# First aggregation of a graph and expert network: mask tiles folded on VectorE, count of 8 blocks

### What is the reference?

```python
def _L0_gnn_ref(cur, incidence_m):
    mask = incidence_m > 0
    head = mask.astype(incidence_m.dtype)
    head = head / jnp.maximum(jnp.sqrt(jnp.sum(head * head, axis=-1, keepdims=True)), EPS)
    inc = incidence_m + head
    edge_fea = inc @ cur
    edge_degree = jnp.sum(inc, axis=-1, keepdims=True)
    return edge_fea / edge_degree

x = x + _L0_gnn_ref(_layernorm(x, axis=-1), adj)
```

### Which lines change?

VectorE adds the upper half of a mask tile's 2048 columns to the lower half, in place and in bf16, and TensorE's count of tiles 2 to 15 then reads 8 blocks of 128 columns where it read 16. Tiles 0 and 1 keep 16. The folds of tiles 2 and 3 stand ahead of VectorE's steps; the fold of tile t+2 stands at the end of its step t. A new semaphore, `mask_folded`, takes the place of `mask_ready` in the counts that read folded tiles. VectorE's loop runs over the steps 8 to 11, where it ran over 8 to 15; the last four steps are written out.

```diff
+            def fold_mask(t, c):
+
+                dve.wait_ge(s["mask_ready"], t + 1)
+                two = mask[:, c % 2, :].rearrange("p (a n) -> p a n", a=2)
+                dve.tensor_tensor(two[:, 0, :], two[:, 0, :], two[:, 1, :], ALU.add).then_inc(s["mask_folded"], 1)
+
             def aggregation_step(t, c, i):
                 heads(t, c % 4, True)
                 finish_rows(t - 2, c % 2)
...
                 normalise_row0(t - 2, c - 2)
                 if c == 5:
                     small_weights()
-
-            sweep(dve, aggregation_step, 2, 8, NT, NT, 4, own, 20)
+                if within(t + 2, NT):
+                    fold_mask(t + 2, c + 2)
+
+            fold_mask(2, 2)
+            fold_mask(3, 3)
+            sweep(dve, aggregation_step, 2, 8, NT - 4, NT, 4, own, 20)
...
             def count(t, half, reused):
 
-                pe.wait_ge(s["mask_ready"], t + 1)
+                blocks = NT // 2 if reused else NT
                 if reused:
+                    pe.wait_ge(s["mask_folded"], t - 1)
                     pe.wait_ge(s["nrm_ready"], t - 1)
-                for j in range(NT):
-                    last = pe.matmul(bank[half][:, 0:P], ones_b[:, :], mask[:, half, j * P:(j + 1) * P], start=(j == 0), stop=(j == NT - 1))
+                else:
+                    pe.wait_ge(s["mask_ready"], t + 1)
+                for j in range(blocks):
+                    last = pe.matmul(bank[half][:, 0:P], ones_b[:, :], mask[:, half, j * P:(j + 1) * P], start=(j == 0), stop=(j == blocks - 1))
                 last.then_inc(s["count_done"], 1)
```

More of the change, by code:

```diff
@@ L250, in build @@
         bank += [banks67[:, 0:512], banks67[:, 512:1024]]
-        names = """b2_in b2_cut_ready b2_stored b2_rows_zero b2_rows_in sign_ready ln0_done y_scaled y_stats_done
+        names = """b2_in b2_cut_ready b2_stored b2_rows_zero b2_rows_in sign_ready ln0_done y_scaled y_stats_done mask_folded
             zeros_ready x0_zeroed const_in consts mask_ready count_done nrm_ready head_ready inc_ready prod_done x1_done vector_link pool_link
```

### Where does the old version spend its time?

How to read it: one execution, slowest core, us unless ns; L and a number is a source line. 1 busy time by engine, 2 the same in 40 slices (tenths; PEclk the granted TensorE clock), 3 DMA queues, 4 the chain that set the end, 5 groups by cost and what they waited for, 6 DMA issues and landing times.

```text
span 712.6 us, 14930 instructions
## 1 busy us (share of the span) xinstructions
PE 644.3 (90%) x3915; PEld 564.8 (79%) x3916; DVE 488.6 (69%) x1324; ACT 330.4 (46%) x691; POOL 320.0 (45%) x466
## 2 busy tenths in 40 slices
PE   1899999999999999979999999999999997999920
PEld 0788788888899999868888888888888886888810
DVE  5788688886555454577588787777767745666657
ACT  5566465512233333238625434444444437687820
POOL 2004688885366556700000355445554435655530
PEclk9999999999999999989999999999999999999975
DMA  9999788992499999482181123222322026443128
GB/s 339 297 262 351 243 259 271 391 399 71 133 334 309 300 296 309 158 293 63 31 320 63 60 97 111 90 74 75 128 86 81 15 81 199 124 123 109 60 89 296
DMA packets 61020, 131.64 MB, mean 185 GB/s; under 512 B 9283, under 2 KB 39255, under 8 KB 54566
## 3 DMA queue, kind: packets, MB, share of 16 engines
q1 hardware_dynamic: 48694, 107.88, 46.3%
q0 software_dynamic: 8016, 16.83, 6.7%
q10 hardware_dynamic: 4256, 6.29, 2.5%
HBM read 88.76 MB, written 45.22 MB: 188 GB/s over the span
## 4 chain that ended last, share of the span: by engine, by line
PE 74%; DVE 10%; issue 4%; POOL 4%; DMA 3%; ACT 2%; SPq 1%; ACTq 0%; POOLq 0%; DVEq 0%
PE bank L1616 14%; PE bank L1611 13%; PE bank L1374 9%; PE bank L1513 8%; PE bank L1674 5%; PE bank L1532 4%; PE bank L1685 3%; PE bank L1507 3%; PE bank L1582 2%; PE bank L1584 2%; PE banks L1447 2%; PE bank L1447 2%; PE bank L1390 1%; DMA w_sb<-pairs_dram 1%; DVE inc_buf L868 1%
## 5 line engine op out<-in xcount | busy, mean ns | idle before, releaser
L460 POOL COPY mx<-mxr 128x2 f32 (+1 forms) x29 | 27.9, 961 | 235.5 <-DVE ixr L913 235.4
L1616 PE MATMUL bank<-rowsP,inc_buf 128*128 128x257 f32 x512 | 116.5, 380 | 0.0
L1611 PE MATMUL bank<-rowsQ,adj_buf 128*128 128x258 f32 x512 | 115.0, 382 | 0.0
L1374 PE MATMUL bank<-rowsP,inc_buf 128*128 128x257 f32 x480 | 112.3, 386 | 0.0
L1611 PEld LDWEIGHTS bank<-rowsQ,adj_buf 128*128 128x128 f32 x512 | 95.5, 189 | 14.0
L1616 PEld LDWEIGHTS bank<-rowsP,inc_buf 128*128 128x128 f32 x512 | 95.6, 189 | 13.6 <-issue 0.2
L1374 PEld LDWEIGHTS bank<-rowsP,inc_buf 128*128 128x128 f32 x480 | 89.8, 192 | 12.1
L478 POOL DMA_INDIRECT x_dram<-xio,slot x64 | 65.8, 1029 | 32.1 <-issue 22.7
L506 POOL DMA_INDIRECT pairs_dram<-slbc,idx_t x64 | 60.2, 940 | 43.4 <-DVE slbc L1043 29.1
L560 POOL DMA_INDIRECT pairs_dram<-slbc,idx_t x39 | 39.6, 1015 | 30.8 <-POOL idx_t L553 14.1
L739 ACT ACTIVATE negs<-negs 128x2048 f32<-128x2048 f32 x16 | 30.6, 1911 | 39.0 <-DVE negs L1224 39.0
(11 more groups left out here) (230 smaller groups left out, 1366.5 us busy)
## 6 DMA issues: line engine op xcount, KB each, us to landing
adj_buf<-in_adjb SPq DMA_DIRECT2D x24, 1024.0 KB, 4.9
x_dram<-rowsQ SPq DMA_DIRECT2D x16, 1028.0 KB
wm<-in_moe SPq DMA_DIRECT2D x32, 384.0 KB, 3.8
w_sb<-in_moe SPq DMA_DIRECT2D x32, 384.0 KB
w_sb<-in_adjb SPq DMA_DIRECT2D x8, 1024.0 KB, 7.6
x_dram<-rowsQ SPq DMA_DIRECT2D x8, 771.0 KB, 13.7
xio<-x_dram SPq DMA_DIRECT2D x64, 96.4 KB, 3.4
adj_buf<-x_dram SPq DMA_DIRECT2D x39, 128.5 KB, 2.1
```

The source lines that it names most:

```text
L1374: last = pe.matmul(bank[2 + half][:, 0:D + 1], inc_buf[:, half, j * P:(j + 1) * P], rowsP[:, j, 0:D + 1], start=(j == 0), stop=(j == NT - 1))
L1611: last = pe.matmul(bank[2 + half][:, 0:DA], adj_buf[:, half, j * P:(j + 1) * P], rowsQ[:, j, 0:DA], start=(j == 0), stop=(j == NT - 1))
L1616: last = pe.matmul(bank[half][:, 0:D + 1], inc_buf[:, half, j * P:(j + 1) * P], rowsP[:, j, 0:D + 1], start=(j == 0), stop=(j == NT - 1))
```

### What were the times without the change?

| | value |
|---|---|
| median of 3 runs | 711.81 us |
| the profiled execution, its own time | 714.34 us |
| its span in the trace | 712.6 us |
| mean granted TensorE clock | 0.972 |
| PE busy, PEld busy | 644.3 us (90%), 564.8 us (79%) |
| DVE busy | 488.6 us (69%) |
| ACT busy, POOL busy | 330.4 us (46%), 320.0 us (45%) |
| chain that ended last, by engine | PE 74%, DVE 10%, issue 4%, POOL 4%, DMA 3%, ACT 2% |

### What did the forecast say?

The prediction took late steps to be bound by a loop of VectorE, GpSimd and TensorE, with TensorE's count on the chain only early. Early gain and late fold cost, -1 and +1.3 us, gave 712.2 us, range 709.8 to 716.5.

### Faster or slower?

Change in run time: +0.48%.

The changed kernel takes 715.13 us, the median of 8 runs (713.70 to 716.90); the kernel before, run beside it, takes 711.97 us (710.51 to 712.97). The ratio is 1.0048, with a 95% interval of 1.0031 to 1.0064: slower by about 3 us. So the two spans, 712.2 and 712.6 us, say nothing of the difference, and the stage must be read step by step.

A forecast was written before the change was run, and what follows sets the result against it.

The forecast's parts named there:

- -1 and +1.3 us: First aggregation: early gain from the shorter count against the fold's cost in late steps; nearly cancelling, to 712.2 us.
- a shorter count gives nothing late in the stage: Late steps of the first aggregation: TensorE waits for GpSimd's pick, so a shorter count only makes it wait earlier.
- the early gain: Early first aggregation: count on the chain, 0.89 us for 16 blocks; halving saves 0.45 us in three or four steps.
- 0.5 us for the folds at the start: Early first aggregation: estimated deduction, since tile 3's fold stands ahead of VectorE's third pair of long operations.
- the length of the fold: VectorE's addition of 1024 elements: guessed at 0.7 us, inside a bound of about 1.15 us.
- that a fold of 0.7 us fits the idle time: VectorE's 0.67 us idle per late step takes the fold but for 0.05 to 0.2 us; ten steps, 0.5 to 2 us.
- the end of the pick behind VectorE's two long operations: Late steps: GpSimd's pick ends behind VectorE's two long operations, so the loop goes VectorE, GpSimd, TensorE.
- the range: Whole kernel: 709.8 to 716.5 us; faster by over 0.2% 0.15, within 0.2% 0.50, slower by over 0.2% 0.35.
- a fold of 1.15 us: Strongest way to a slower kernel: VectorE ends every step 0.5 us late, ten times, giving 716 us.

### Why was the prediction right in its range and wrong about the fold?

The changed kernel is slower by 0.48% (0.31% to 0.64%), measured at 715.13 us. The forecast was 712.2 us, no difference, within 709.8 to 716.5. (Its terms, -1 and +1.3 us on 711.81, add up to 712.1.) The main cause is that the fold holds up GpSimd, whose result TensorE waits for: GpSimd's cast takes 0.66 us instead of 0.18 under the fold, and a late step of the stage takes 8.95 to 9.00 us on average instead of 8.70.

**Right: a shorter count gives nothing late in the stage.** The prediction read this from one step of the kernel before that has no count and lasts 8.73 us all the same, because TensorE then waits for the choice of experts (the pick) that GpSimd makes. With the count halved and no fold at all, the late steps stayed at 8.71 us (8.70 before), TensorE waited about 0.4 us for the pick in each (2.7 us in seven), and the kernel's ratio was 0.999 (0.9973 to 1.0007).

**Right in sign, too large, and eaten by the fold: the early gain.** The prediction counted 1.3 to 1.8 us, less 0.5 us for the folds at the start. With the count halved alone the stretch from the second to the sixth pair of VectorE's long operations (the two passes of 2.29 us that make a tile's weights) took 31.42 us instead of 32.31, a gain of 0.9 us, of which 0.45 us were left at the end of the stage. In the changed kernel the stretch took 32.41 and 32.94 us in two traces: nothing is left. Statistics of the fold's length at its place, which let GpSimd's cast run, took 32.40 us; so early the gain goes even where the cast is not held. With the first two folds taken out the stretch took 31.97 us, but the kernel's ratio was 1.0043, so the start is not where most of the time goes.

**Right: the length of the fold.** Guessed at 0.7 us, it lasts 0.68 us.

**Wrong: that a fold of 0.7 us fits the idle time.** This is the step that failed. It priced the fold by VectorE's idle time alone, 0.67 us a step, and so at 0.05 to 0.2 us a step. In the late steps VectorE did keep up: it still idled 0.29 or 0.83 us before its first long operation. What the fold takes away is GpSimd's time to make the pick. The prediction had itself placed the end of the pick behind VectorE's two long operations, but did not ask what one more operation on VectorE does to the same pick. GpSimd's cast, which took 0.18 us, lasts 0.66 us when it starts under the fold; its compare then misses the gap ahead of the two long operations, and each of these lets go of only one instruction of the chain. The pick comes 0.5 us later in every second step (5.33 us after VectorE's first long operation began, 4.79 before), TensorE waits up to 0.9 us for it, and steps of 8.73 and 9.27 us take turns: 8.95 to 9.00 us on average against 8.70.

**Partly luck: the range.** Its upper end stood on a fold of 1.15 us that would make VectorE 0.5 us late in every step. Neither happened; a wait for GpSimd of about the same size, in every second step, took its place.

**The main cause, shown.** The operation at the fold's place was replaced by two others of the same length, with the count of 8 blocks in both. Statistics of 512 f32 elements, one input from SBUF, 0.68 to 0.69 us long: GpSimd's cast was not held (0.18 us under them), late steps 8.58 us, ratio 0.9984 (0.9969 to 1.0000). The fold's own addition, two inputs from SBUF, written where nothing reads it in this stage, 0.67 to 0.69 us long: the cast took 0.66 us in every second late step, late steps 8.95 us, ratio 1.0055 (1.0032 to 1.0077). So the slowdown of the late steps comes from the addition holding up GpSimd, not from VectorE's time, nor from the write into the mask. That it is the second input that holds GpSimd is likely but not shown: the statistics also differ from the addition in type and in writing 6 elements instead of 1024, and VectorE's normalisation, with one input, holds GpSimd too (0.30 us for a copy of 0.18 us). The Trainium skill, "SBUF — State Buffer", section "SBUF: two separate sides", states that a VectorE operation that has two SBUF inputs, or runs in a mode that uses two ports, takes a port pair that it shares with GpSimd for the whole instruction, and that a GpSimd operation that starts behind it waits (with two inputs, one that reads SBUF). The trace agrees for the addition, 0.66 against 0.18 us; in which mode the normalisation ran no run shows.

**The sum.** Counted from the second pair of long operations, the stage took 139.66 us before and 142.09 us in the changed kernel's second trace, 2.43 us more: 1.98 us in eight late steps (71.58 against 69.60 us), 0.76 us in the step of the sixth tile, where VectorE also prepares small weights and was already the last to finish, 0.10 us early, -0.06 us at the seventh tile's wait, -0.35 us behind the last step. In the first trace the stage came out equal (139.77 us), because a wait of TensorE of 1.8 us near 75 us and the slow products behind it (16 in 5.40 us instead of 3.72), which are in both traces of the kernel before, were missing; in the second trace the wait was there, 2.81 us long. So this sum is that of single traces, and does not add up the 3 us between the medians.

**Open.** On a second chip the changed kernel measured 0.82% slower (0.56% to 1.08%), some 5.9 us (0.0082 of 713.87), and its trace there spans 718.1 us against 712.6. The stage with its start holds 3.1 us of that (its end moved from 166.41 to 169.51 us), the layers behind it 0.8 us, and the last expert layer 1.3 us, whose products took 95.9 us from first to last instead of 94.5. That layer took 93.9 us with the addition of two inputs, 95.6 us with the statistics of one and 94.0 us in the changed kernel's first trace, so it does not follow the fold, and what moves it was not tried. Nor was it tried to place the fold where GpSimd has nothing to do.

### What carries over to other kernels?

Idle time of an engine is not free room: before an operation is put there, look at what the other engines do in that gap, above all at GpSimd: here VectorE's operations with two inputs from SBUF held it, and one with a single input did too. Where a step without the work lasts as long as a step with it, taking the work away pays nothing, and any cost of the replacement is a loss. To tell an operation's own time from what it holds up elsewhere, replace it by one of equal length that leaves the other engine free, and change one thing at a time: here the replacement differed in inputs, type and output at once.

### What did the runs show of the hardware?

GpSimd's small instructions, 0.18 to 0.46 us long when free, last until VectorE's two-input operation is over or shortly after when they start behind it: 2.58 us at one of 2.29 us, 0.66 us under one of 0.68 us. Under the normalisation with one input (0.41 us) they last 0.25 to 0.30 us instead of 0.18; under the statistics of 512 elements (0.69 us) the cast ran in 0.18 us. Between two operations of 2.29 us with two inputs, 0.03 to 0.05 us apart, one got through, at most two. The addition in bf16 took 0.68 us for 1024 elements, where an f32 addition takes 2.28 us for 2048. The Trainium skill, "VectorE: DVE Perf Modes", section "The perf-mode tier table (the rule you actually need)", gives a bf16 `tensor_tensor` twice the f32 rate; the two lengths agree with that if each holds a fixed part of 0.15 us, an estimate worked out from the two at that factor.

TensorE's granted clock did not fall after every wait of the same length. Each stretch below lies behind such a wait, with the busy time of PE, PEld, DVE, ACT and POOL, then the granted clock, the DMA share and GB/s. In the kernel before, behind a wait of 1.77 us near 74 us:

```profile
74.40:76.40 2.00, 1.97 (x6) 1.61 (x7) 1.51 (x10) 0.28 (x1) 1.26 (x2) 0.57 0.77 250
```

In the first trace of the changed kernel, 1.3 us behind a wait of 2.09 us for the first fold:

```profile
33.40:35.40 2.00, 2.00 (x8) 1.60 (x8) 1.12 (x2) 2.00 (x3) 0.00 (x0) 0.58 0.70 213
```

In its second trace, at the same place, behind a wait of 2.10 us:

```profile
34.00:36.00 2.00, 2.00 (x11) 1.78 (x11) 1.10 (x2) 2.00 (x3) 0.00 (x0) 1.00 0.73 233
```

Behind about 2 us of idle TensorE the clock was 0.57 and 0.58 of full in the first two, nearer to the lower of its two levels (1.2 GHz) than to the upper (2.4 GHz), and 16 products took 5.40 us there; in the third it stayed at 1.00, and they took 3.72 us.
